# Five engines' step orders laid out anew in a two-layer graph network with attention

**Profiler page.** The page is one execution under the profiler, slowest core; times in us unless marked ns, Lnnn a source line. Parts: engine busy times, 40 slices in busy tenths (PEclk is TensorE's granted clock), DMA queues, the critical chain, the costliest instruction groups (busy, mean ns, idle before and its releaser), DMA issues. The chain is left out here.

```text
span 2212.7 us, 47657 instructions
## 1 busy us (share of the span) xinstructions
PE 1951.0 (88%) x16608; PEld 1247.1 (56%) x16608; DVE 1871.9 (85%) x4590; ACT 1584.3 (72%) x2842; POOL 1158.3 (52%) x1433
## 2 busy tenths in 40 slices
PE   6899899898989989898998989899898999989654
PEld 4566466565656656565665655556565555656332
DVE  4357989889898988989888898888989898988877
ACT  4347777877777787777768777686877777777665
POOL 4463555656455555645556465465646545554421
PEclk9899999999999999999999999999999999999665
DMA  5207898987878888787887888788887987977997
GB/s 192 65 21 167 142 183 170 179 179 153 184 144 190 173 178 182 147 184 148 181 178 160 186 148 192 146 184 173 164 186 154 187 155 173 174 161 156 176 180 146
DMA packets 942863, 361.80 MB, mean 164 GB/s; under 512 B 823968, under 2 KB 917920, under 8 KB 942624
## 3 DMA queue, kind: packets, MB, share of 16 engines
q1 hardware_dynamic: 942624, 358.77, 79.3%
HBM read 119.54 MB, written 37.75 MB: 71 GB/s over the span
## 5 line engine op out<-in xcount | busy, mean ns | idle before, releaser
L899 ACT ACTIVATE scores<-scores,neg_max 128x512 f32<-128x512 f32 x768 | 505.1, 667 | 230.2 <-DVE neg_max L1084 227.6
L1090 DVE SCALAR_TENSOR_TENSOR p_split<-scores,p_split 128x512 f16<-128x512 f32 x768 | 514.1, 680 | 78.5 <-ACT p_split L906 77.5
L1084 DVE CUSTOM_DVE_ANT_0 scores<-scores,bias 128x512 f32<-128x512 f32 x768 | 522.6, 697 | 46.1 <-PE scores L765 42.0
L906 ACT ACTIVATE p_split<-scores 128x512 f16<-128x512 f32 x768 | 452.8, 602 | 71.2 <-DMA pT<-p_split 68.0
L765 PE MATMUL scores<-k_stack,q_stack 96*128 96x512 f16 x768 | 278.0, 401 | 133.6 <-DVE p_split L1090 132.3
L779 PE MATMUL heads_out<-v_sb,pT 128*128 128x66 f16 x3072 | 265.4, 195 | 44.8 <-DMA pT<-p_split 30.1
L779 PEld LDWEIGHTS heads_out<-v_sb,pT 128*128 128x128 f16 x3072 | 222.3, 100 | 107.9 <-DMA pT<-p_split 42.0
L781 PE MATMUL heads_out<-v_sb,pT 128*128 128x34 f16 x3072 | 254.9, 182 | 0.0
L781 PEld LDWEIGHTS heads_out<-v_sb,pT 128*128 128x128 f16 x3072 | 206.1, 98 | 50.5 <-issue 6.0
L1248 POOL TENSOR_TENSOR heads<-heads,inv_sum 128x128 f32<-128x128 f32 x192 | 77.0, 401 | 275.9 <-DVE inv_sum L1101 275.8
L1220 POOL TENSOR_TENSOR erow<-erow,adjT_sb 128x512 f32<-128x512 f32 x128 | 163.7, 1279 | 70.4 <-ACT erow L840 70.4
(11 more groups left out here) (126 smaller groups left out, 5606.6 us busy)
## 6 DMA issues: line engine op xcount, KB each, us to landing
qk_dram<-qk_split SPq DMA_DIRECT2D x96, 256.0 KB, 2.8
q_stack<-qk_dram SPq DMA_DIRECT2D x144, 128.0 KB, 2.8
k_stack<-qk_dram SPq DMA_DIRECT2D x144, 128.0 KB, 3.1
adjT_sb<-in_adjT SPq DMA_DIRECT2D x64, 256.0 KB, 3.0
bias<-in_adj SPq DMA_DIRECT2D x64, 256.0 KB, 3.2
xT_stage<-in_xT SPq DMA_DIRECT2D x48, 256.0 KB, 3.6
rows<-in_x SPq DMA_DIRECT2D x16, 768.0 KB, 5.0
pT<-p_split SPq DMA_TRANSPOSE x768, 3.3
```

The lines of the kernel that those rows point to most:

```text
L899: nc.scalar.activation(scores[s % SCORES][:, :], scores[s % SCORES][:, :], ACT.Exp, bias=neg_max[:, s % UNITS:s % UNITS + 1], scale=-1.0). ...
L906: nc.scalar.mul(p_split[:, s % SPLITS, 0, :], scores[s % SCORES][:, :], P_SCALE).then_inc(p_hi_done, 1)
L1084: nc.vector.tensor_tensor_reduce(out=scores[s % SCORES][:, :], in0=scores[s % SCORES][:, :], in1=bias[:, i, :], scale=-1.0 / SCORE_SCALE, ...
L1090: nc.vector.scalar_tensor_tensor(out=p_split[:, s % SPLITS, 1, :], in0=scores[s % SCORES][:, :], scalar=P_SCALE, in1=p_split[:, s % SPLITS ...
```

**Old kernel.**

| what | value |
|---|---|
| median of three runs | 2216.48 us (2215.21 to 2219.09) |
| the profiled execution's own time | 2214.64 us |
| its span | 2212.7 us |
| mean granted TensorE clock | 0.948 |
| PE busy | 1951.0 us (88%) |
| DVE busy | 1871.9 us (85%) |
| ACT busy | 1584.3 us (72%) |
| POOL busy | 1158.3 us (52%) |

**Reference program.**

```python
for l in range(2):                                   # layer 0 and layer 1
    u_left = einsum('bih,bjh->bij', h, h @ W_left[l].T) / temper
    u_right = einsum('bih,bjh->bij', h, h @ W_right[l].T) / temper
    u = u_left * adj_tri + u_left * diag_mask + u_right * swapaxes(adj_tri, 1, 2)
    e = exp(u) * adj
    ctx = (e / (sum(e, axis=2, keepdims=True) + 1e-10)) @ (h @ W_lin[l].T + b_lin[l])
    h = relu(layer_norm(ctx, ln_a[l], ln_b[l]))
x = _layernorm(x + h)
scores = einsum('bhqd,bhkd->bhqk', q, k) / sqrt(32) + beta * adj
probs = softmax(where(adj > 0, scores, -9e15))
out = _layernorm(x + einsum('bhqk,bhkd->bhqd', probs, v))
```

**Patch.** Every string of `ORDERS` is replaced, apart from the PE's first two; steps that a list leaves over follow at the end of its turn, as before. No instruction, buffer, size or semaphore changes. The middle turn's lists of three engines are shown; those of GpSimd, SyncE and of the other turns change in the same manner.

```diff
@@ -191,112 +191,111 @@
...
         'turn': (
-            "K3 G1 K1 F2 G1 F1 K2 G1 F2 G3 K1 G1 F1 G1 K1 F1 G1 K2 G1 F1 K1 F1 K1 G2 F1 K1 F2 K1 G2 F1 K2 G2 "
-            "F3 K1 G1 K1 G1 F1 K2 G1 F2 G2 K1 G1 F2 K2 G1 F1 G2 K1 G1 F1 K1 F1 G1 F1 G1 K1 G1 K2 F1 K1 F1 G2 "
-            "K2 F2 K1 F2 K2 G2 F2 K1 F1 K1 G1 F1 K2 G1 F2 G3 F1 K2 F1 K1 G1 K1 G1 F2 K1 G1 F1 K1 G1 F2 K1 G1 "
-            "K1 G1 F1 K1 G1 F2 K1 G4 F1 G2"
+            "F1 K4 F1 G3 K1 G1 F1 G1 K1 F2 G1 F1 K1 G1 K1 G1 F1 K1 G1 K1 G1 F1 G1 F1 K1 F1 K1 G1 K2 F1 G1 F1 "
+            "K1 G1 F1 K1 G1 F1 G1 K1 F1 G1 F1 G1 K2 G1 F1 K1 F1 G2 K1 F1 G1 F2 G2 F1 G1 K2 F1 K1 G1 K1 F1 G2 "
+            "K1 F2 G1 K2 F1 G1 F1 G1 K1 G1 F1 K1 F1 K2 F1 G1 K3 F2 K1 F1 G1 F1 K2 F1 G4 F1 K1 F1 K1 F1 G2 K1 "
+            "F1 K1 G1 F1 K1 G1 F1 K1 F1 G1 K2 F2 G1 K1 F1 G1 K1 G2 F1 G2 F1 G2"
         ),
...
     SCALAR: {
...
         'turn': (
-            "P1 K1 B1 F1 K1 B1 K1 F1 B1 F2 B2 P1 K1 B1 K1 B1 F1 K1 B1 F1 K2 B1 F1 B1 K1 F1 K1 B2 F1 K1 B2 F2 "
-            "K2 B1 F1 B2 K1 Q1 F1 Q1 B1 K1 F1 Q1 K1 F2 K1 B1 F2 B1 F1 B1 K1 B1 K2 A1 F2 A1 B3 A1 K1 B1 F1 K1 "
-            "A1 K1 A1 F2 A1 K1 F1 A1 K1 A1 K2 F1 K1 A1 F1 K1 F1 A1 K1 F2 K2 A2 F1 B2 K1 B2 F1 K1 F1 K1 A2 F2 "
-            "K1 A2 X1 K1 B1 A1 B2 F2 K2 A1 Q1 F1 X1 F1 K1 Q1 F1 K1 F1 A1 K1 P1 A1 F2 K1 F1 A1 K1 A1 K1 P1 F1 "
-            "Q1 X1 Q1 F2 A3 K1 A1 Q2 A1 K2 A2 F1"
+            "K1 B1 K1 B1 F1 P1 B1 K1 F1 K1 F1 B1 K1 B2 F1 K1 B1 F1 K1 F1 K1 B1 F1 P1 B1 K1 F1 K1 B1 F1 B2 K1 "
+            "B2 F1 K1 F1 K1 B3 F1 Q1 F1 K1 Q1 B1 K1 F1 Q1 F1 K2 B2 F1 B1 K1 F1 K1 B1 F1 K1 A1 F1 K1 F1 A2 F1 "
+            "B1 K1 B1 A1 F1 A1 K1 F1 K1 A1 K1 A1 F1 K1 F2 K1 B2 A1 K1 F1 A1 F1 K2 A2 F1 K1 F1 A1 K1 F2 K1 B2 "
+            "F1 K1 B1 F1 B1 K1 A1 K1 A1 F1 X1 K1 B2 A2 B1 A1 F1 K1 F2 K1 A1 K1 Q2 F1 K1 F1 P1 A1 K1 X1 F1 K1 "
+            "A2 F1 K1 F1 X1 A1 P1 K1 F2 K1 F1 Q1 K1 Q1 A3 Q1 A1 K1 Q1 A3 F2"
         ),
...
     VECTOR: {
...
         'turn': (
-            "K1 F1 M1 B1 F1 K1 B1 K1 F1 N1 F2 B2 N1 B1 K1 B1 F1 K1 B1 M1 K1 B2 K2 F1 B1 M1 F1 B1 K2 F1 B2 K1 "
-            "F2 B1 F1 B1 M1 K3 F1 Q1 F1 Q1 F2 N1 K1 Q1 K1 N1 K1 M1 F1 B1 F2 B2 K1 B1 K1 B1 K1 F1 A1 F1 B1 A1 "
-            "F1 A1 K1 M1 A1 K1 F1 K1 F1 A1 F1 B1 K1 A3 M1 K1 B1 K2 F1 A1 F1 K1 B1 K1 M1 F1 A1 B1 K1 F2 B1 A1 "
-            "K1 F1 K1 B1 F1 A1 F1 M1 K1 F1 A1 F1 K2 A2 K1 F2 M1 K1 B3 F2 K2 Q1 F2 K1 Q1 K1 M1 A1 K1 F3 N1 A1 "
-            "K1 A1 N1 K1 F1 K1 A2 M1 Q1 F2 A1 Q1 N1 K1 N1 Q2 F1 A1 K2 A2"
+            "K1 M1 F1 B1 F1 K1 B2 K1 B1 F1 N1 K1 F2 K1 B2 F1 M1 B1 K1 F1 N1 B1 K2 B1 F1 K1 B2 F1 M1 F1 N1 K1 "
+            "B3 F1 K1 B1 K1 F1 K1 M1 N1 F1 Q1 K1 Q1 F3 K2 Q1 M1 B1 K1 F1 B1 K1 F1 K1 B1 F1 B2 F1 K1 A1 F1 B1 "
+            "A1 K1 A1 F1 A1 K1 M1 F1 B1 F1 A1 K1 B1 K1 A1 F1 K1 A1 F1 A1 M1 K1 F1 K1 F1 A2 B1 K1 A1 F1 K1 F1 "
+            "K1 B1 M1 B1 F1 K1 F1 K1 B1 F1 A1 K1 M1 F1 K1 A1 F1 K1 A1 K1 A1 K1 B2 F1 B1 F2 K1 M1 K1 F1 K1 Q1 "
+            "F1 Q1 F1 K1 A1 M1 K2 F1 A1 F1 A1 K1 F3 A2 K1 N1 A1 Q1 K1 M1 K1 F1 Q2 N1 Q1 N1 A1 K1 A1 F1 A1 N1"
         ),
...
```

More of the change, by code:

```diff
@@ L193 @@
         'turn': (
[4 rows of a table removed]
[4 rows of a table added]
         ),
         'drain': (
[4 rows of a table removed]
[3 rows of a table added]
         ),
         'last': (
[3 rows of a table removed]
+            "F1 K1 F1 K2 F1 K1 G1 F1 K2 F1 G1 F1 K2 G1 F1 K1 F3 K4 F2 K2 F2 K1 F2 K3 F1 K1 F3 K1 F1 K3 F2 K2 "
+            "F2 K1 F2 K4 F2 K1 F2 K2 F2 K1 F1 K1 F2 K1 F1 K2 F2 K1 F1 K2 F1 K1 F1 K1 F1 K2 F2 K1 F1 K2 F2 K7"
         ),
@@ L212 @@
         -1: (
-            "X1 H2 X1 H1 X1 H1 A5 H1 A3 H1 A1 H1 A3 H1 A3 X2 A2 H1 A3 X1 A9"
+            "X1 H1 X2 H2 A7 H1 A5 H1 A3 X1 A2 H2 A1 X1 H1 A11 H1 X1"
         ),
         0: (
-            "P1 B2 P1 B20 A2 B2 A1 B1 A2 B1 A7 B4 A3 X1 B1 A1 B1 A1 B1 X1 Q1 A1 Q1 A4 X1 Q2 A4 Q2 A3"
+            "B6 P1 B15 A1 B1 A3 B1 P1 B1 A1 B1 A2 B1 A7 B4 A1 B2 A1 B1 A1 Q1 A1 Q1 A2 X1 A1 X1 A1 Q1 A3 Q1 A1 "
+            "Q2 A3 X1"
         ),
         'turn': (
[5 rows of a table removed]
[5 rows of a table added]
         ),
         'drain': (
[4 rows of a table removed]
[4 rows of a table added]
         ),
         'last': (
[3 rows of a table removed]
[3 rows of a table added]
         ),
@@ L238 @@
         -1: (
-            "H3 A3 H1 A2 H1 A4 H1 A2 H1 A4 H1 A3 H1 A6"
+            "H3 A9 H1 A7 H1 A1 H2 A4 H1 A3 H1"
         ),
         0: (
-            "B19 A1 B2 A4 B2 A2 B2 A2 B2 A6 B3 Q2 A5 Q1 A1 Q3 A3"
+            "B19 A1 B1 A1 B1 A4 B1 A1 B1 A2 B1 A2 B1 A1 B1 A1 B1 A2 B3 Q1 A1 Q1 A4 Q1 A1 Q3 A3"
         ),
         'turn': (
[5 rows of a table removed]
[5 rows of a table added]
         ),
         'drain': (
[5 rows of a table removed]
[5 rows of a table added]
         ),
         'last': (
[4 rows of a table removed]
[4 rows of a table added]
         ),
@@ L266 @@
         -1: (
-            "X3 A1 J2 A1 J1 A2 J1 A7 X3 A1"
+            "X3 J2 A4 J2 A7 X1 A1 X2"
         ),
         0: (
-            "P4 B5 J1 B5 J1 B1 J1 B1 J1 B2 A1 B3 A6 V1 A3 V1 A1 V2 X3 A1"
+            "P1 B1 P1 B4 J1 B7 P1 J1 B1 A1 B2 A1 B1 A1 J1 A1 J1 A1 B1 A6 V1 X1 V1 X1 V1 A1 P1 X1 V1"
         ),
         'turn': (
-            "P2 M1 N1 P1 B1 P1 B1 M1 B1 M1 B2 J1 B3 M1 B1 J1 B2 J1 N1 M1 B2 J1 M1 A1 B2 M1 B1 A2 M1 A1 B1 A1 "
-            "M1 A2 V1 A1 V1 A2 V1 A1 X1 M1 P1 M1 P1 X1 V1 N1 P2 A1 M1 X1 N1"
+            "P1 M1 P1 B1 P1 N1 M1 B1 P1 B5 N1 B4 M2 B2 J1 B1 A1 J2 M1 B1 A1 M1 J1 B1 A2 B1 M2 A2 X1 A5 P1 M2 "
+            "V1 P2 M1 V1 X1 A1 N1 M1 X1 V1 P1 V1 N1"
         ),
         'drain': (
-            "P2 M1 N1 P2 M1 B1 N1 B1 M1 B4 M1 B5 M1 B1 M1 B4 M2 B1 M1 V3 P1 M1 P1 M1 N1 P1 M1 N1 P1 V1"
+            "P1 M1 N1 P1 M1 P1 B3 P1 B1 N1 B2 M1 B2 M1 B3 M2 B5 M1 B1 M1 P1 V2 M1 V1 P2 M1 P1 M2 N2 V1"
         ),
         'last': (
-            "P1 M1 P2 N1 P1 M1 N1 M9 N1 M1 N1 M1 N1 M1 N1"
+            "P1 M1 N1 M1 P3 N1 M9 N1 M1 N1 M1 N1 M1 N1"
         ),
@@ L284 @@
         -1: (
-            "H1 X1 H1 X1 H1 X1 H2 J1 H1 J1 H1 J1 H1 J1 H1 X2 H1 X1"
+            "X1 H1 X2 H4 J4 H2 X1 H1 X1 H1 X1 H1"
         ),
         0: (
-            "P1 X1 R1 P1 J1 X1 J1 P1 J2 S1 X1 S3 G4"
+            "X1 R1 P1 X1 J2 P1 J2 S1 G1 X1 P1 S2 G2 S1 G1"
         ),
         'turn': (
-            "P1 K1 X1 K1 X1 K1 N1 K5 J1 K2 J1 K1 J1 K3 S2 K2 J1 K3 N1 G1 K1 R1 K8 G1 K8 P1 K3 S1 P1 K1 S1 K2 "
-            "X1 K1 G1 K1 P1 G1 K1 N1 S2 K1 N1 K2 G2"
+            "K2 P1 K6 N1 J1 K1 X1 K1 J1 K1 J1 K3 J1 K2 S1 N1 K2 R1 K4 S1 K2 G1 K1 G1 K9 X1 K3 P1 X1 K3 S1 P1 "
+            "K1 S1 K3 G1 P1 K1 G1 K1 S2 K1 G1 N1 K1 G1 N1"
         ),
         'drain': (
-            "P1 K3 N1 K12 N1 K2 S2 K2 G1 K1 R1 K1 G1 K14 P1 K3 S1 K1 S1 P1 G1 K1 S1 K2 S1 G1 P1 N1 G1 K2 G1 "
-            "K2 N1 K2"
+            "K4 P1 K5 N1 K8 S1 K1 N1 K2 R1 K4 S1 K2 G2 K9 P1 K2 S1 K2 P1 K1 S1 K1 G1 K1 G1 K3 P1 S2 K3 G1 N2 "
+            "G1"
         ),
         'last': (
-            "P1 S1 K3 S1 G1 K1 N1 K2 G1 K1 N1 K36 N1 K7 N3"
+            "K5 P1 K1 S1 K3 G1 K11 S1 K6 G1 K13 N1 K5 N1 K6 N4"
         ),
```

**Forecast.** The prediction took the PE to bound the kernel, with only its idle time able to shrink: 1.2 and 2 us a turn gained, 1.2 of 3.2 staying, 17 us in 14 turns, so 2200 us, 2178 to 2226 in 8 of 10 cases.

**After the run.** New time over old: 0.9709, so faster.

The changed kernel takes 2151.18 us (median of three runs, 2150.09 to 2153.5) where the kernel before took 2216.48: a ratio of 0.9709, 95% interval 0.969 to 0.9728, so 65 us or 2.9% less. The span of the profiled execution went from 2212.7 to 2149.1 us.

The account below looks back on a forecast made before the run.

Parts of the forecast that it names:

- That the PE bounds, with VectorE nearly as full: Middle of the run: TensorE (PE) bounds the kernel, busy 128.30 of 140 us, VectorE 125.65.
- That only its idle time can shrink: No engine's work changes, so only the PE's idle time can shrink: about 12 of 140 us, 11 us a turn.
- More work ahead of layer 1's first weight products takes 1.2 us a turn of their wait for the split input: Start of PE's middle turn: 3.3 us of work in place of 1.95 takes about 1.2 of 1.8 us a turn.
- Fewer consecutive scores matmuls save 2 us a turn of the wait for VectorE's low half: PE's middle turn: consecutive scores matmuls come 5 times rather than 14, saving 2 of 6.4 us a turn.
- VectorE's wait for ScalarE's high half gives back more than half, so 1.2 of 3.2 us a turn stay: VectorE, nearly as full, waits for ScalarE's high half (49.0 us in 1400); 1.2 us a turn stay, 17 us in 14 turns.
- The sign: Whole kernel: the change makes it faster, chance 0.56; same 0.18, slower 0.26.
- The first and last turns count as nothing: The first turns and the last two: no gain or loss counted.
- The slower side, 2230 us by a wait for the high half that grows by half: ScalarE and VectorE out of step: wait grows 2.3 us a turn, up to 14 us in all; slower had chance 0.26.

**Why the prediction missed.**

The forecast was 2200 us, 2178 to 2226; the kernel took 2151. Faster was right; the gain forecast was 16 us, a quarter of the 65 that came.

**The main cause.** The gain comes from the lists of several engines together, and most of it in the 14 middle turns (129.9 to 126.1 us each, 54 of 65 us). In a middle turn 48 units of attention pass, each one head for 128 query rows: ScalarE makes the exponential of its scores and the 16-bit high half of that, then VectorE makes the low half, which frees the unit's scores bank for the PE. In the new lists VectorE waits less for what it needs: for ScalarE's high halves and for the steps of layers and projections, which are mostly ScalarE's too, it waited 11.5 us a turn before (4.8 and 6.7) and 6.3 after (5.3 and 1.0). Its idle time fell from 14.6 to 9.6 us a turn, and that of the PE, which waits mostly for VectorE, from 10.9 to 8.0.

The PE's list doesn't do this by itself: its new list alone, among the old ones, which took 2218 to 2219 us in the same runs, gave 2537 us. ScalarE's new list was not tried alone, but its old one with every high half ahead of the next exponential gave 2363: the wait for the high half fell to 2.9 us a turn, those for layers and projections rose to 20.1. With the PE's scores matmuls spread, so that fewer stand in a row, it was 2222, and with this spread and 12 high halves early 2257.

In the changed kernel two features matter, each of which takes the whole gain when it alone is spoilt. With 29 of 48 high halves put late the kernel took 2247 us, and VectorE waited 15.0 us a turn for them, 0.4 for layers and projections. With nine pairs of scores matmuls put together it took 2236 us; about half of that loss was the PE's longer busy time at a lower granted clock (0.95 in place of 0.99). Moving 24 other steps of ScalarE by one place of its list each cost 14 us; the late high halves moved by 51 places in all and cost 96, some three times as much a place. For the PE there is no such control.

What makes the new lists fit is not shown. That units pass more evenly doesn't do it alone: the starts of their low halves scatter less in the changed kernel (a standard deviation of 1.14 us, before 1.76), but just as little (1.13) with the high halves late and the gain gone. The time for which a unit holds its scores bank goes with the result in most runs (9.55 us before, 8.73 after, 9.61 with the high halves late, 8.74 with the 24 other steps moved), but that is no proof either. VectorE's and GpSimd's new lists were not tried alone, so their part stays open.

**That the PE bounds, with VectorE nearly as full: right. That only its idle time can shrink: wrong.** The PE's idle time fell by 2.9 us a turn, and its busy time for the same 10382 matmuls in ten turns from 1193.67 to 1180.63 us, 1.3 us a turn, for which the sum had no term. The granted clock over these turns rose from 0.98 to 0.99: the trace's clock records hold 54.6 us at 1.2 GHz before and 30.7 after. If work takes twice as long there, that is some 12 of the 13 us, an estimate. But with the high halves late the same matmuls took 1196.73 us at 0.99, so busy time moves by as much without the clock, and the clock's share stays open.

**More work ahead of layer 1's first weight products takes 1.2 us a turn of their wait for the split input: right on the wait, wrong on its worth.** That wait fell from 1.75 to 0.24 us. But the same new start of the turn alone, in the kernel before, took the wait away and left 2225 us, 1.0019 of the kernel before, since the wait for VectorE's low half grew by 1.0 us a turn. In the changed kernel, undoing it gave 2160 us, with an interval that overlaps that of the changed kernel.

**Fewer consecutive scores matmuls save 2 us a turn of the wait for VectorE's low half: right on the wait, wrong on what its worth hangs on.** The wait fell by 1.4 us. Spread alone in the kernel before it fell by 2.0 us, and the PE waited 2.5 us more for VectorE's reduction, so that no time came of it.

**VectorE's wait for ScalarE's high half gives back more than half, so 1.2 of 3.2 us a turn stay: the step that failed.** The two waits of the PE fell by 2.9 us a turn, near the 3.2 forecast, and nothing was given back: the PE's whole idle time fell by the same 2.9, and with the 1.3 us of busy time a turn became 4.2 us shorter in the ten turns (3.8 over all 14). VectorE's wait for the high half grew by 0.5 us a turn, its others together shrank by 5.5. The term was worked out from the PE's places against one wait of VectorE; the new lists of ScalarE and VectorE came into the prediction as a risk only. Against the old ones everything was given back: each of the PE's two changes alone gave no time (2225 and 2222 us against 2218). The 6.7 us of VectorE's waits for layers and projections and the 2.96 us ahead of the high half were in the trace of before and in no term.

**The sign was in part luck.** Both gains were worked out from the places of the PE's steps, and the PE's new list alone lost 319 us. That the two waits came near their forecast doesn't bear out this mechanism.

**The first and last turns count as nothing: mis-sized.** The stretch ahead of the attention lost 6.4 us and the last two turns 3.4.

**The slower side, 2230 us by a wait for the high half that grows by half: it did not come** (the wait went from 4.8 to 5.3 us a turn). The mechanism is real: with the high halves late in the changed kernel that wait rose to 15.0 us a turn.

**What to carry to other kernels.**

In this kernel, fixed step lists on engines that feed each other in a ring were one schedule: the worth of one list's change could not be read from one engine's waits, and changing one list alone gave no gain or a loss where all together gained. A wait taken away on the engine that bounds came back at another step while its supplier's list stayed; so first ask of the supplier why it is late, and of its supplier too. When such a schedule is laid out anew, add up all waits of an engine that feeds the bounding one, as a step moved ahead can shorten one of them and lengthen another. A measure that looks better, such as the evenness of the units, is worth a run in which it stays good and something else is spoilt.

**What the runs showed of the hardware.**

VectorE's add of two tiles that both lie in SBUF, float32 128x128, got slower in the changed kernel though the instruction is the same: the median of 80 went from 0.29 to 0.87 us. The instructions of that line in ten turns of the kernel before (duration ns min/median/max):

```profile
L1005 DVE TENSOR_TENSOR erow<-erow,diag_part x80: 291/292/1342, 321.3 to 1567.3; 128x128 f32<-128x128 f32 x80
```

and of the kernel after:

```profile
L1004 DVE TENSOR_TENSOR erow<-erow,diag_part x80: 291/866/1305, 311.3 to 1519.5; 128x128 f32<-128x128 f32 x80
```

The timeline of the kernel after (start us, duration us) shows a long one that begins inside an add of GpSimd and ends 0.15 us behind it, and a short one 10 us on with no GpSimd instruction beside it:

```profile
311.07 1.26 POOL L1204 TENSOR_TENSOR bias<-bias,masked 128x512 f32<-128x512 f32 x1 [0.33 <-ACT bias L909]
311.27 1.21 DVE L1004 TENSOR_TENSOR erow<-erow,diag_part 128x128 f32<-128x128 f32 x1
...
321.29 0.29 DVE L1004 TENSOR_TENSOR erow<-erow,diag_part 128x128 f32<-128x128 f32 x1
```

All of the line took 33 us in ten turns before and 60 after, while VectorE's busy time rose by 8 us net. The subtraction that makes hw_lo, of which one input lies in PSUM, took 0.68 us on average in both kernels, beside GpSimd as without it. The Trainium skill, page "SBUF — State Buffer", section "SBUF: two separate sides", says that VectorE and GpSimd share one pair of ports, which the first to start holds for its whole instruction, and that a VectorE instruction with two SBUF inputs contends for it with a GpSimd instruction that reads SBUF. This trace agrees: 0.29 us alone, and 1.21 us beside GpSimd's 1.26, which read the tiles bias and masked.

The clock falls in short stretches even in a busy middle turn: by the trace's clock records 14 times in the ten turns before and 7 times after. Of the kernel before, around one of them (the stretch and its length in us, then busy time and count of PE, PEld, DVE, ACT and POOL, the granted clock, DMA share, GB/s):

```profile
643.00:647.00 4.00, 2.98 (x32) 1.75 (x31) 3.97 (x16) 3.53 (x7) 2.49 (x3) 1.00 0.67 99
647.00:651.20 4.20, 2.45 (x27) 1.45 (x26) 4.20 (x14) 4.11 (x8) 0.86 (x3) 1.00 0.52 98
651.20:654.60 3.40, 3.40 (x9) 1.21 (x8) 2.69 (x7) 3.37 (x8) 1.11 (x1) 0.50 0.53 102
```

The PE was busy for 2.45 of 4.20 us at the full 2.4 GHz, and in the stretch after that it is granted half, 1.2 GHz, just when it has work all the time.
